# Reordering transfers at the start of the attention stages, and moving one GpSimd wait, in a four-layer gated cross-attention network

## The edit

- In a cross-attention stage, SyncE's steps for batches 0 to 2: the loads of the values of batches 2 and 3, which stood in step 1 behind the keys of batch 4 and the row maxima of batch 2, now stand in step 0; the store of the last query group, which stood in step 2, now stands between them. In step 0 the order is now: keys 3, maxima 1, queries of group 1, values 2, store, values 3.
- In the self-attention stage the two transfers of `norm.load` are issued behind the twelve of group 1, and GpSimd's wait for all of `loaded` (these two among it), which stood in batch 3, now stands ahead of its first instruction.

The values of one batch are 357 KB and 41 KB, the store 672 KB, a transfer of query or key parts of a group 224 KB, a gain row with its copies 128 KB.

```diff
@@ -1100,12 +1100,9 @@
                     if b == 0:
                         q.stored(sp, G - 2)
                         load_queries(1, range(len(Q_PART)))
-                    if b == 1:
                         load_values(2, 2)
-                        load_values(3, 3)
-                    if b == 2:
                         q.store(sp, G - 1, q_last)
-                    if b > 0 and has(b, 3):
+                    if has(b, 3):
                         at_least(sp, at_pv, (n0 + b) * STEPS if has(b, -1) else 0)
                         load_values(b + 3, place(3))
                     if GB <= b < B - GB and b % GB < 2:
@@ -1443,8 +1440,8 @@
             def sync(sp):
+                inputs.load(sp, 1)
                 norm.load(sp)
-                inputs.load(sp, 1)
                 for g in range(2, G):
                     sp.wait_ge(se_scores, (g - 1) * GB * 4)
                     inputs.load(sp, g)
@@ -1454,6 +1451,8 @@
             def gpsimd(pool):
+
+                pool.wait_ge(loaded, loaded_all)
 
                 def step(g):
                     for b in range(GB):
@@ -1463,8 +1462,6 @@
                             if k == 2 and g * GB + b >= 3:
                                 norm.deviation(pool, g * GB + b - 3)
-                            if k == 3 and g * GB + b == 3:
-                                pool.wait_ge(loaded, loaded_all)
                             if k == 3 and g * GB + b >= 4:
                                 norm.scale_kept(pool, g * GB + b - 4)
```

## What the kernel has to compute

```python
x = x + jnp.tanh(g_xattn[0]) * _L0_xattn_ref(_layernorm(x), ctx, ctx, ...)      # cross
x = x + jnp.tanh(g_ffn[0])   * _L0_ffn_ref(_layernorm(x), ...)
x = x + jnp.tanh(g_xattn[1]) * _L1_xattn_ref(_layernorm(x), ctx, ctx, ...)      # cross
x = x + jnp.tanh(g_ffn[1])   * _L1_ffn_ref(_layernorm(x), ...)
x = x + jnp.tanh(g_xattn[2]) * _L2_xattn_ref(_layernorm(x), ctx, ...)           # self, then cross
x = x + jnp.tanh(g_ffn[2])   * _L2_ffn_ref(_layernorm(x), ...)
x = x + jnp.tanh(g_xattn[3]) * _L3_xattn_ref(_layernorm(x), ctx, ctx, ...)      # cross, masked
x = x + jnp.tanh(g_ffn[3])   * _L3_ffn_ref(_layernorm(x), ...)

# _L2_xattn_ref
attn_out = _mha(x, x, x, wq1, ..., inv_mask)
h1 = _ln(x + attn_out, g1, be1)          # _ln has a gain row g and a shift row be
cross = _mha(h1, enc_output, enc_output, wq2, ...)
h2 = _ln(h1 + cross, g2, be2)
# _mha
scores = jnp.einsum('bhqd,bhkd->bhqk', q, k) / jnp.sqrt(DEPTH)
scores = scores + mask * -1e9
out = jnp.einsum('bhqk,bhkd->bhqd', softmax(scores), v)
```

## The kernel as it stood

| | before |
|---|---|
| time, median of 3 runs | 2864.8 us (2861.41 to 2867.35) |
| the profiled execution: its time / its span | 2867.35 us / 2865.6 us |
| busy: PE / PEld / DVE / ACT / POOL | 89% / 73% / 62% / 47% / 39% |
| chain that ended last: PE / DVE / DMA / POOL / issue / SPq | 59% / 11% / 9% / 6% / 6% / 3% |
| mean granted TensorE clock | 0.938 of full speed |

### Its profile

How to read it: one execution, slowest core, us unless ns; L and a number is a source line. 1 busy time by engine, 2 the same in 40 slices (tenths; PEclk the granted TensorE clock), 3 DMA queues, 4 the chain that set the end, 5 groups by cost and what they waited for, 6 DMA issues and landing times.

```text
span 2865.6 us, 57253 instructions
## 1 busy us (share of the span) xinstructions
PE 2549.8 (89%) x21445; PEld 2091.8 (73%) x21445; DVE 1781.3 (62%) x3888; ACT 1345.8 (47%) x2700; POOL 1125.5 (39%) x1424
## 2 busy tenths in 40 slices
PE   7999799897997999979799898888868995999995
PEld 7999578794786777746477566666745885999995
DVE  5665588215884344268578446787778884566665
ACT  4444366324664111247566533444444663555563
POOL 3444411004113333347622233643453113677772
PEclk9999799997997999989899999889988996999998
DMA  8888776234760000063385300000008643565663
GB/s 226 241 241 241 210 195 178 100 122 127 197 194 16 1 1 1 1 169 88 94 209 155 128 1 6 1 0 1 1 22 220 178 121 133 201 220 204 205 224 112
DMA packets 145580, 357.06 MB, mean 125 GB/s; under 512 B 26064, under 2 KB 102480, under 8 KB 130816
## 3 DMA queue, kind: packets, MB, share of 16 engines
q1 hardware_dynamic: 133584, 268.38, 33.4%
q0 software_dynamic: 11760, 85.51, 8.4%
HBM read 260.55 MB, written 84.54 MB: 120 GB/s over the span
## 4 chain that ended last, share of the span: by engine, by line
PE 59%; DVE 11%; DMA 9%; POOL 6%; issue 6%; ACT 5%; SPq 3%; PEld 0%; POOLq 0%; PEldq 0%; DVEq 0%; ACTq 0%
PE ps L3159 8%; PE ps L1193 6%; PE ps L1203 5%; PE ps L1177 5%; DMA key_parts<-arena 5%; PE ps L3170 5%; PE ps L1748 3%; PE ps L2350 2%; PE ps L2109 2%; POOL arena L428 2%; PE ps L928 2%; PE ps L2343 2%; PE ps L2099 2%; PE ps L1190 2%; PE ps L2059 2%
## 5 line engine op out<-in xcount | busy, mean ns | idle before, releaser
L1307 ACT ACTIVATE arena<-ps 125x448 f32<-125x448 f32 x768 | 405.1, 545 | 270.9 <-PE ps L1193 267.1
L1340 DVE TENSOR_REDUCE arena<-ps 112x2 f32<-112x750 f32 x384 | 348.3, 930 | 84.6 <-PE ps L1177 83.2
L502 POOL TENSOR_SCALAR ln_var<-ln_mv 112x1 f32<-112x1 f32 x160 | 43.2, 270 | 731.4 <-DVE ln_mv L496 726.9
L1193 PEld LDWEIGHTS ps<-arena,wreg 98*125 98x125 bf16 x2304 | 213.3, 141 | 74.0 <-issue 32.0
L3159 PE MATMUL ps<-moe_x_r,moe_w_r 128*128 128x256 f32 x2016 | 254.7, 288 | 4.0 <-DVE arena L3315 2.6
L3159 PEld LDWEIGHTS ps<-moe_x_r,moe_w_r 128*128 128x128 f32 x2016 | 248.8, 194 | 7.0 <-DVE arena L3315 2.8
L1193 PE MATMUL ps<-arena,wreg 98*125 98x112 bf16 x2304 | 235.3, 226 | 16.7 <-DMA arena<-arena 11.4
L1177 PE MATMUL ps<-wreg,arena 96*112 96x375 bf16 x768 | 201.0, 348 | 23.2 <-DMA arena<-arena 10.6
L1203 PE MATMUL ps<-arena 125*17 125x112 f32 x6144 | 199.8, 263 | 0.6 <-ACT arena L1307 0.6
L428 POOL TENSOR_TENSOR arena<-arena 128x375 bf16<-128x375 f32 x128 | 114.4, 917 | 172.1 <-ACT arena L365 172.1
L285 PE MATMUL ps<-kv_ctx_r,kv_w_r 128*128 128x376 f32 x768 | 146.4, 340 | 23.1 <-DVE kv_w_r L391 14.4
(11 more groups left out here) (367 smaller groups left out, 5864.9 us busy)
## 6 DMA issues: line engine op xcount, KB each, us to landing
wreg<-key_parts SPq DMA_DIRECT2D x288, 187.5 KB, 3.8
key_parts<-arena SPq DMA_DIRECT2D x128, 281.2 KB, 4.1
values<-arena SPq DMA_DIRECT2D x64, 357.0 KB
arena<-values SPq DMA_DIRECT2D x64, 357.0 KB
arena<-query_parts SPq DMA_DIRECT2D x84, 224.0 KB, 4.3
arena<-key_parts SPq DMA_DIRECT2D x96, 187.5 KB, 3.9
wreg<-in_e_w SPq DMA_DIRECT2D x16, 704.0 KB, 5.4
query_parts<-arena SPq DMA_DIRECT2D x14, 672.0 KB, 5.8
```

The source lines that it names most:

```text
L1193: mm = pe.matmul(ps[0:KN, bank, g * T:(g + 1) * T], keys[r][:, hd, c * KN:(c + 1) * KN], queries(b)[:, hd, :], start=not masked, stop=not ...
L1307: act.activation(probs[k % PROBS], ps[0:KN, 4 + k % 2, 0:GT], ACT.Exp, scale=scale).then_inc(at_probs, 1)
L1340: dve.tensor_reduce(negmax[r % 2][:, 2 * p:2 * p + 2], ps[0:T, 2 * (p % 2):2 * (p % 2) + 2, 0:S2], AX.X, ALU.max, negate=True).then_inc(at ...
```

## Expected

TensorE and VectorE were taken to carry the attention stages, with the change acting through when SyncE's transfers land. Self-attention 10, first two cross-attention stages 8.6 and last two 2 sum to +20.6 us: about 2885 us, range 2873 to 2893.

## Measured

Run time went up by 1.1%.

The changed kernel takes 2894.3 us (median of 4 runs, 2893.0 to 2895.7) against 2863.1 us before on the same chip: 1.0108 times as long, with a 95% interval of 1.0091 to 1.0126, or about 31 us more. The profiled execution took 2895.4 us, its span is 2893.7 us.

A forecast was written before the change was run, and what follows sets the result against it.

The forecast's parts named there:

- The self-attention step: Self-attention stage: gain rows land at 1276.4, delaying GpSimd's first subtraction from 1265.8; nearly all 10.6 us stays, taken as +10.
- The delay of the maxima: Cross-attention stages: about 1.5 MB ahead of batch 2's row maxima, 6.3 us at 237 GB/s; landing near 377.5, not 371.2.
- the cross-attention term: Cross-attention stages: TensorE goes on later at batch 2, +4.3 us in each of the first two, +1 in each of the last two.
- The benefit that was there: First two cross-attention stages: earlier issue removes TensorE's waits for batch 2's values, 1.52 and 0.85 us, 2.4 us together.

## Afterwards

### Why the prediction was wrong in size, and what held

The forecast was slower, 2885 us with a range up to 2893; measured are 2894.3 us, 31 us more than before instead of about 20. The direction and the path of the loss held, one term was too small: that of the cross-attention stages.

**Main cause.** Two kinds of transfers that an engine needs soon were put behind large ones in SyncE's queue. In the four cross-attention stages the values of batches 2 and 3 and a store, 1.5 MB, went ahead of the row maxima of batch 2 (3.5 KB each), and TensorE waited for these 4.5, 5.8, 4.4 and 2.1 us, where it had waited 1.5, 0.9, 0 and 0. The cross-attention part alone took 1.0069 times as long (1.0041 to 1.0096, about 20 us). In the self-attention stage the gain rows went behind 2.75 MB, and GpSimd was made to wait for them ahead of its first subtraction, which started at 1278.8 in place of 1265.8. This part alone took 1.0054 times as long (1.0034 to 1.0074, about 15 us).

**The self-attention step held.** It was forecast that the gain rows land when the queue empties, at 1276.4, and that 10 of 10.6 us stay. They landed at 1278.7 in a trace in which this stage starts 1.7 us later, and TensorE's first transpose moved by 11.2 us more than what lay before it. With the early wait kept but the gain rows issued first the kernel took 2863.0 us against 2863.7: the wait alone costs nothing that can be measured. The saturated queue was read rightly from two window rows. The size is at the low end: the part alone cost 11.5 us between the medians and 15.5 by the ratio (10 to 21).

The Trainium skill, "DMA: Bandwidth & Descriptors", section "Queues, rings and completion order", says that each DMA engine takes up one queue's descriptors in the order of the ring, while completion is not promised in that order. On the order the traces agree: here the gain rows, issued last, landed last (1278.08 and 1278.67, the last transfer of the group at 1278.03).

**The delay of the maxima held roughly.** It was put at 6.3 us, from 1.5 MB at 237 GB/s. Measured from the moment at which TensorE is ready for batch 2, the maxima came 4.6, 5.7, 6.6 and 4.9 us later than before in the four stages.

**The step that failed is the cross-attention term: 10.6 us forecast, about 20 measured** (12 to 27 by the interval of that part alone). It was 4.3 us for each of the first two stages and 1 us for each of the last two. Two errors, both readable from the trace before:

- The last two stages were given 1 us each because they "start batch 2 later". The slack, the time between the landing of the maxima and their first use, was not looked up. In the third stage the maxima landed at 1454.47 and TensorE needed them at 1456.78, 2.3 us of slack; in the fourth at 2202.16 and 2205.13, 3.0 us. A delay of 6.3 us less that slack is 4.0 and 3.3 us, and waits of 4.4 and 2.1 us were measured, 4.5 us more than the 2 forecast. The first two stages came out near the forecast (added waits of 3.0 and 4.9 us for 8.6).
- The clock was put at nothing. TensorE ran at full clock through batch 2 before. After the new idle time the granted clock was at 0.50 for 3.4, 13.7, 6.8 and 6.8 us. The stretches around batch 2 grew by 25.9 us, of which the added waits are 14.4, and 11.5 came on top; with the cross-attention part alone they grew by 22.2, of which 12.8 are added waits and 9.4 came on top. That this is the half clock is shown in one stage only: kept busy through the wait by spare products, TensorE stayed at 1.0 in the third stage and lost nothing beyond the 3.4 us without real work, against 6.2 us lost for a wait of 4.1 without them. What the clock costs in the whole kernel stays open: the two times, 1.0051 and 1.0069, have overlapping intervals, in two of three stages the products did not fill the wait, and part of the difference between them is a wait at the start of the third stage, 4.04 us without the products and 2.59 with them.

The Trainium skill, "TensorE: Matmul & The Clock Gate", section "Why this matters for your kernels", advises against idle gaps between matmul bursts, as the clock falls back to half. The traces agree: half clock followed each wait of 4 us and more at batch 2, and also waits of 2.90, 2.51, 2.17 and 1.86 us there. Waits of 1.62 us and less left the clock up, but for two in the fourth stage, 1.61 and 0.96 us, with another idle time of 0.80 and 1.55 us about 3 us ahead of them.

**The benefit that was there is real but small.** TensorE's waits for the values of batch 2 (1.5 and 0.9 us) did vanish. Moving only those values early, 0.4 MB, gave 0.9997 (0.9978 to 1.0016): no gain that can be measured, since the maxima then arrive last. Moving both loads of values and not the store cost 1.0037 (1.0019 to 1.0056). The loss grows with the bytes that are put ahead of the maxima.

### What to carry to other kernels

In the full queue of this kernel a transfer landed by its place and not by its size: the second of the 3.5 KB transfers with the maxima took 6.0 to 8.8 us from issue to landing. Before moving a load earlier, list the small transfers issued behind it, and compare the time that its bytes take with the slack between each one's landing and its first use. Look up that slack in every stage that runs the code, and in more than one execution: in the third cross-attention stage, where nothing waits for the maxima today, it was 2.3 us in the trace before, and 1.1 and 0.7 us in two other kernels with the same order of transfers. When a change adds an idle time of some us to a TensorE that runs at full clock, add a term for the half clock behind it, and take its size from such stretches of the same trace.

### Unexpected of the hardware

The clock fell after shorter idle times than had been thought of: with both loads of values early and the store left in its place, a wait of 2.90 us at batch 2 of the second cross-attention stage had 6.8 us at 0.50 with it, and with the self-attention part alone a wait of 1.86 us at the same place had 3.4 us.

It did not depend on this one wait alone. In the fourth stage 6.8 us of half clock came with a wait of 1.61 us (the cross-attention part alone), and none with one of 1.62 us at the same place (the store left in its place). The traces show one difference: where the clock fell, TensorE had been idle for 0.80 us already 3 us earlier, and where it stayed up it had not. The two other kernels with half clock in the fourth stage have that earlier idle time too: 0.57 us ahead of a wait of 2.06 in the changed kernel, and 1.55 us ahead of only 0.96 in the kernel with the spare products. No run tried it by itself. The cross-attention part alone:

```profile
2219.43 0.53 PE L1174 MATMUL ps<-arena 96*112 96x375 bf16 x2 [0.80 <-DVE arena L1333]
...
2222.69 0.61 PE L1187 MATMUL ps<-unit,arena 112*125 112x448 bf16 x1 [1.61 <-issue]
```

With the store left in its place:

```profile
2201.80 0.37 PE L1188 MATMUL ps<-unit,arena 112*125 112x448 bf16 x1 [1.62 <-issue]
```

Leaving a store of 672 KB out of the queue shortened the waits for the maxima only by 1.4 to 2.0 us in the first three stages, and not at all in the fourth, less than its 2.9 us at 237 GB/s; why was not tried.
